# Picking more source rows with one-hot matmuls instead of gathers in two edge passes

### Which function is being tuned?

```python
def ccorr(a, b):
    fa = jnp.fft.rfft(a, axis=-1)
    fb = jnp.fft.rfft(b, axis=-1)
    return jnp.fft.irfft(jnp.conj(fa) * fb, n=d, axis=-1)

def comp_layer(x, edge_index, edge_type, rel, w_in, w_out, w_loop, ...):
    def direction(idx, etype, W):
        row, col = (idx[0], idx[1])
        norm = compute_norm(row, col, n)
        m = ccorr(x[col], rel_full[etype]) @ W
        m = m * norm[:, None]
        return jax.ops.segment_sum(m, row, num_segments=n)
    in_res = direction(edge_index[:, :ne], edge_type[:ne], w_in)
    out_res = direction(edge_index[:, ne:], edge_type[ne:], w_out)
    loop_res = ccorr(x, loop_rel) @ w_loop
    out = (in_res + out_res + loop_res) * (1.0 / 3.0) + bias
    ...
x, r = comp_layer(init_emb, ..., init_rel, ...)   # 64 features in
x, r = comp_layer(x, ..., r, ...)                 # 128 features in
```

### What was edited?

In the first pass 16 groups (64 tiles) are picked by TensorE, every 11th, with three blocks beside each of nine groups in place of two beside thirteen. In the second pass, which had no picking, ten groups have three of their four tiles picked: the half of the node table in use is loaded into SBUF, split in slices into three bf16 parts by VectorE (two steps beside each of ten groups, once per half), masks for two blocks are made beside each of 13 groups, and 18 matmuls of 128 columns per group add the rows up in the free part of the seventh PSUM bank. VectorE copies the rows into the gather ring's slot. The parts lie where the first chunk of the adjacency was loaded early in the second pass; that load now waits for the last pick.

```diff
-        PICK_BLOCKS = 2
-        PICK_EVERY = 14
-        PICK_FIRST = 25
-        PICKS = 12
+        PICK_BLOCKS = 3
+        PICK_EVERY = 11
+        PICK_FIRST = 20
+        PICKS = 16
         PICK_RING = 5
         picked = [PICK_FIRST + PICK_EVERY * i for i in range(PICKS)]
+        THREES = 3
+        THREE_BLOCKS = 2
+        THREE_PARTS = 2
+        SLICE = 5
+        SLICES = BLOCKS // SLICE
+        threes_at = [[12 + 13 + 16 * i + 90 * h for i in range(5)] for h in range(2)]
+        threes = threes_at[0] + threes_at[1]
+        table_in = anew(kept_adj, 32 * CHUNKS)
...
+        class Threes:
+
+            def __init__(self, parts, room, whole, d):
+                self.whole = whole
+                self.parts = parts[0:LO, 0:3 * BLOCKS * d].rearrange("p (b s f) -> p b s f", s=3, f=d)
+                W = THREES * P
+                at = 3 * BLOCKS * d
+                self.ones = [parts[0:LO, at + u * W:at + (u + 1) * W] for u in range(PICK_RING)]
+                assert at + PICK_RING * W <= parts.shape[1]
+                self.rem = room[0:LO, 0:SLICE * d].rearrange("p (b f) -> p b f", f=d)
+                self.dst = [room[0:LO, SLICE * d + u * W:SLICE * d + (u + 1) * W] for u in range(2)]
+                self.at = 6 * BANK + BANK - THREES * d
+
+            def blocks_beside(self, g):
+
+                for i, G in enumerate(threes):
+                    begun = G - 1 - -(-BLOCKS // THREE_BLOCKS)
+                    if begun <= g < G - 1:
+                        past = THREE_BLOCKS * (g - begun)
+                        return i, range(past, min(BLOCKS, past + THREE_BLOCKS))
+                return 0, ()
+
+            def part_steps_beside(self, g):
+
+                for h in range(2):
+                    begun = 2 if h == 0 else threes_at[0][-1]
+                    past = THREE_PARTS * (g - begun)
+                    if 0 <= past < 4 * SLICES:
+                        return [4 * SLICES * h + n for n in range(past, past + THREE_PARTS)]
+                return []
...
-                    for k in range(GROUP):
+                    for k in tiles_of(g):
...
-                            if g == DEEP and beside is not None:
-                                beside(sp)
+                            if trio is not None:
+                                if g == threes[-1] + RING + AHEAD:
+                                    sp.wait_ge(pick_done.sem, BLOCKS * len(threes) + pick_done.base)
+                                    beside(sp)
+                                for h in range(2):
+                                    if g == (0 if h == 0 else threes_at[0][-1]):
+                                        if h:
+                                            sp.wait_ge(parts_made.sem, 4 * SLICES + parts_made.base)
+                                        for rows in ROWS:
+                                            sp.dma_start(trio.whole[rows, :, :], table_d[d][h * NODES:(h + 1) * NODES, :]
+                                                         .rearrange("(b p) f -> p b f", p=LO)[rows, :, :]).then_inc(table_in.sem, 16)
+                                if g + 14 - RING in threes:
+                                    i = threes.index(g + 14 - RING)
+                                    if i >= 2:
+                                        sp.wait_ge(pick_ones_made.sem, BLOCKS * (i - 1) + pick_ones_made.base)
+                                    t = threes[i] * GROUP
+                                    sp.dma_start(trio.dst[i % 2], dst_d.rearrange("(a t) p -> a (t p)", a=1)[:, t * P:(t + THREES) * P]
+                                                 .to_broadcast([LO, THREES * P])).then_inc(dsts_in[i % 2].sem, 16)
...
+                        def slice_step(n):
+
+                            h, at = n // (4 * SLICES), n % 4
+                            blocks = slice(n // 4 % SLICES * SLICE, (n // 4 % SLICES + 1) * SLICE)
+                            whole, parts = trio.whole[:, blocks, :], trio.parts[:, blocks, :, :]
+                            if n % (4 * SLICES) == 0:
+                                dve.wait_ge(table_in.sem, 32 * (h + 1) + table_in.base)
+                                if h:
+                                    dve.wait_ge(pick_done.sem, BLOCKS * len(threes_at[0]) + pick_done.base)
+                            if n >= 1:
+                                dve.wait_ge(parts_made.sem, n + parts_made.base)
+                            if at == 0:
+                                step = v.tensor_copy(parts[:, :, 0, :], whole)
+                            elif at == 1:
+                                step = v.tensor_tensor(trio.rem, whole, parts[:, :, 0, :], ALU.subtract)
+                            elif at == 2:
+                                step = v.tensor_copy(parts[:, :, 1, :], trio.rem)
+                            else:
+                                step = v.tensor_tensor(parts[:, :, 2, :], trio.rem, parts[:, :, 1, :], ALU.subtract)
+                            step.then_inc(parts_made.sem, 1)
+
+                        def three_ones(i, b):
+
+                            n = i * BLOCKS + b
+                            if b == 0:
+                                dve.wait_ge(dsts_in[i % 2].sem, 16 * (i // 2 + 1) + dsts_in[i % 2].base)
+                            if n >= PICK_RING:
+                                dve.wait_ge(pick_done.sem, n - PICK_RING + 1 + pick_done.base)
+                            h = threes[i] // (GROUPS // 2)
+                            v.tensor_scalar(trio.ones[n % PICK_RING], trio.dst[i % 2], float(-LO * (b + h * BLOCKS)), part[0:LO, :],
+                                            ALU.add, ALU.is_equal).then_inc(pick_ones_made.sem, 1)
+
+                        def three_rows(i):
+
+                            rows = gx[fetched.index(threes[i]) % DEEP][:, 0:THREES, :].rearrange("p g f -> p (g f)")
+                            summed_at = psum[:, trio.at:trio.at + THREES * d]
+                            dve.wait_ge(pick_done.sem, (i + 1) * BLOCKS + pick_done.base)
+                            v.tensor_copy(rows, summed_at).then_inc(pick_out.sem, 1)
+                            dve.wait_ge(pick_out.sem, 2 * i + 2 + pick_out.base)
+                            v.memset(summed_at, 0.0).then_inc(pick_out.sem, 1)
...
+                            if trio is not None:
+                                for n in trio.part_steps_beside(g):
+                                    slice_step(n)
+                                i, blocks = trio.blocks_beside(g)
+                                for b in blocks:
+                                    three_ones(i, b)
+                                if g + 1 in threes:
+                                    three_rows(threes.index(g + 1))
...
+                        def three(i, b):
+
+                            n = i * BLOCKS + b
+                            if b == 0:
+                                pe.wait_ge(parts_made.sem, 4 * SLICES * (threes[i] // (GROUPS // 2) + 1) + parts_made.base)
+                            if b == 0 and i:
+                                pe.wait_ge(pick_out.sem, 2 * i + 1 + pick_out.base)
+                            pe.wait_ge(pick_ones_made.sem, n + 1 + pick_ones_made.base)
+                            for k in range(THREES):
+                                for s in range(3):
+                                    mm = nc.tensor.matmul(psum[:, trio.at + k * d:trio.at + (k + 1) * d],
+                                                          trio.ones[n % PICK_RING][:, k * P:(k + 1) * P],
+                                                          trio.parts[:, b, s, :], start=False, stop=False, skip_group_check=True)
+                            mm.then_inc(pick_done.sem, 1)
...
+                                if u == 0 and trio is not None and g + 1 in threes:
+                                    pe.wait_ge(pick_out.sem, 2 * threes.index(g + 1) + 3 + pick_out.base)
...
+                            if trio is not None:
+                                i, blocks = trio.blocks_beside(g)
+                                for b in blocks:
+                                    three(i, b)
...
+            def tiles_of(g):
+
+                return range(THREES, GROUP) if picks is None and g in threes else range(GROUP)
...
-            edge_pass(d, summed[:, :, 0, :] if T == 1 else summed[:, 0, :, :], rel_parts, gx, middle_f32, beside, fetched, picks)
+            trio = Threes(threes_room[0], threes_room[1], summed[:, 1, :, :], d) if threes_room is not None else None
+            edge_pass(d, summed[:, :, 0, :] if T == 1 else summed[:, 0, :, :], rel_parts, gx, middle_f32, beside, fetched, picks, tiles_of, trio)
...
+                           threes_room=(adj_first[:], y1_room[:]),
```

(26 more changed lines are left out.)

### What did one profiled run look like?

One profiled execution on the slowest core, in us unless ns is written; L12 is line 12 of the kernel. 1 busy time (PEld: TensorE's weight loads), 2 busy tenths in 40 slices (PEclk: granted clock), 3 DMA queues, 4 the chain that ended last, 5 costly groups with the idle time before them and its releaser, 6 DMA issues.

```text
span 3108.3 us, 46194 instructions
## 1 busy us (share of the span) xinstructions
PE 2069.8 (67%) x13832; PEld 1635.7 (53%) x13833; DVE 1783.6 (57%) x4420; ACT 1337.6 (43%) x3335; POOL 1952.8 (63%) x1982
## 2 busy tenths in 40 slices
PE   1068877688585776777667776566666666666667
PEld 0056544344343776667666665355554554554544
DVE  7989999877633644444444433454444454444453
ACT  5289987201111644445344443443333443333322
POOL 0677777503325777777777773677777777777700
PEclk9565676588795666666666655787677777777778
DMA  1000000292002322222222221532222232232272
GB/s 39 1 1 2 2 2 1 43 199 32 6 11 64 78 61 57 58 57 58 60 59 57 58 50 31 138 94 78 78 78 77 77 80 77 78 77 77 62 169 56
DMA packets 173480, 185.13 MB, mean 60 GB/s; under 512 B 67812, under 2 KB 145504, under 8 KB 172489
## 3 DMA queue, kind: packets, MB, share of 16 engines
q1 hardware_dynamic: 103159, 102.78, 14.6%
q0 software_dynamic: 63424, 76.90, 10.2%
q10 hardware_dynamic: 6656, 2.40, 0.3%
HBM read 154.91 MB, written 27.01 MB: 59 GB/s over the span
## 4 chain that ended last, share of the span: by engine, by line
POOL 35%; DVE 21%; PE 18%; issue 17%; DMA 3%; ACT 2%; DVEq 1%; PEldq 0%; ACTq 0%; SPq 0%; PEld 0%; POOLq 0%
POOL adj_again_middle L1704 35%; DVE adj L695 5%; DVE oh_dst L724 4%; PE psum L1207 4%; PE psum L1884 3%; DMA adj_again_middle<-gather_table,gidx_s 3%; PE psum L1935 3%; DVE adj_again_middle L1791 2%; PE psum L1203 2%; DVE runs L459 1%; ACT sq_src L663 1%; DVE rank L468 1%; PE psum L1461 1%; ACT oh_src L675 1%; DVE adj L619 1%
## 5 line engine op out<-in xcount | busy, mean ns | idle before, releaser
L1704 POOL DMA_INDIRECT adj_again_middle<-gather_table,gidx_s x1520 | 1484.1, 976 | 541.1 <-issue 454.1
L1749 ACT ACTIVATE adj_again_middle<-cst,lo_s 128x125 f32<-128x125 f32 x1664 | 527.2, 388 | 1035.8 <-PE psum L1935 1030.9
L1791 DVE TENSOR_TENSOR adj_again_middle<-adj_again_middle,psum 128x256 f32<-128x256 f32 x1176 | 442.6, 417 | 913.6 <-DMA adj_again_middle<-gather_table,gidx_s 393.7
L1935 PE MATMUL psum<-adj_again_middle,oh_s 128*125 x3328 | 692.7, 360 | 169.3 <-DVE adj_again_middle L1854 150.1
L1884 PE MATMUL psum<-rel_parts,oh_t 128*128 128x96 bf16 (+1 forms) x4704 | 545.3, 279 | 359.8 <-DVE adj_again_middle L1791 213.4
L1935 PEld LDWEIGHTS psum<-adj_again_middle,oh_s 128*125 128x125 f32 x3328 | 609.5, 264 | 214.1 <-issue 204.6
L1884 PEld LDWEIGHTS psum<-rel_parts,oh_t 128*128 128x128 bf16 x4704 | 414.6, 123 | 456.8 <-issue 222.1
L302 POOL DMA_INDIRECT sorted_edges<-rec,row_i x392 | 391.3, 998 | 213.3 <-issue 127.2
L770 PE MATMUL psum<-oh_dst,oh_src 128*125 128x300 bf16 (+2 forms) x784 | 326.5, 506 | 80.4 <-DVE oh_dst L724 62.0
L1753 ACT ACTIVATE oh_s<-adj_again_middle,cst 128x500 f32<-128x500 f32 x416 | 296.1, 712 | 13.6
L770 PEld LDWEIGHTS psum<-oh_dst,oh_src 128*125 128x125 bf16 x784 | 150.7, 192 | 184.8 <-issue 85.6
(11 more groups left out here) (422 smaller groups left out, 1666.2 us busy)
## 6 DMA issues: line engine op xcount, KB each, us to landing
tb<-sorted_types SPq DMA_DIRECT2D x392, 128.0 KB, 3.1
adj_again_middle<-gather_table,gidx_s POOLq DMA_INDIRECT x1520, 2.5
adj_saved<-adj SPq DMA_DIRECT2D x6, 2734.4 KB
adj_again_middle<-adj_saved SPq DMA_DIRECT2D x3, 2734.4 KB
sorted_edges<-rec,row_i POOLq DMA_INDIRECT x392
adj_again_last<-adj_saved SPq DMA_DIRECT2D x2, 2734.4 KB
adj_again_middle<-sorted_dsts SPq DMA_DIRECT2D x12, 250.0 KB
adj_again_first<-adj_saved SPq DMA_DIRECT2D x1, 2734.4 KB
```

Of the source, the lines that this page charges most:

```text
L1704: nc.gpsimd.indirect_dma_start(gx[q % DEEP][:, k, :], None, table_d[d], bass.IndirectOffsetOnAxis(ap=gidx_s[:, t:t + 1], axis=0),).then_in ...
L1749: sq = nc.scalar.activation(sq_s[:, k, :], iota[:, 0:LO], ACT.Square, bias=lo_s[:, t:t + 1], scale=-1.0)
L1791: mul = v.tensor_tensor(part_prod[:, u * SUB:(u + 1) * SUB, s, :].rearrange("p g (a f) -> p g a f", a=2), rows[:, :, s * d // 2:(s + 1) * ...
L1935: mm = nc.tensor.matmul(psum[0:LO, bass.ds((buckets[n] - less) * d, d)], oh_s[j % OH_S][:, k, :], prod[:, bass.ds(tiles[n] * d, d)], start ...
```

### How long did it take before?

| | |
|---|---|
| time, median of 3 runs | 3106.79 us (3106.48 to 3116.82) |
| profiled execution | 3110.1 us, span 3108.3 us |
| first edge pass, gathers | from 954.6 us |
| second edge pass, last gather | 2952.5 us |
| busy over the span | PE 67%, DVE 57%, ACT 43%, POOL 63% |
| chain that ended last, by engine | POOL 35%, DVE 21%, PE 18%, issue 17%, DMA 3% |
| granted TensorE clock, mean | 0.706 of full speed |

### Faster or slower?

The edit saved 1.4% of the run time.

The changed kernel takes 3068.51 us, median of 3 runs (3067.77 to 3069.78), against 3106.79 us before: 38 us or 1.2% by the medians. The ratio is put at 0.9863 with a 95% interval of 0.984 to 0.9886, which is 1.4% or 43 us; the interval holds both, and the kernel is faster clear of the noise. The profiled executions have spans of 3068.0 us and 3108.3 us, 40 us apart.

What follows compares the result with a forecast made beforehand. GpSimd's gathers were taken to bound both edge passes: 46 fewer at 1.275 us save 58.7 us, giving 3048 us. With 10 us taken off the gain for a full ring, 3058 us was expected, between 3045 and 3100.

Steps and rivals of the forecast that it cites:

- The main cause of the gain: Both edge passes: GpSimd's row gathers bind at 1.275 us each, so 46 removed gathers save 58.7 us.
- nearly all of 20: First pass: 16 gathers removed; TensorE's loaded groups about fit the gathers' 918 us, so nearly all of 20 us is gained.
- TensorE's room: Second pass, loaded groups: chain of 6.8 us on the slow clock, about 5.5 at mean clock 0.74, against a 5.6 us budget.
- A TensorE that idles less: Second pass: TensorE should hold the higher clock, where the chain is estimated at 4.2 us a group.
- the strongest way to the other side: Second pass: clock stays low, chain takes 6.3 us or more, 130 x 0.7 us outweighs the gathers, about 3130 us; slower 0.15.
- the deduction: Both passes: 10 us taken off the gain for stretches where the ring of fetched rows runs full.
- VectorE's masks: Second pass, loaded groups: two masks, about 0.75 us, run beside TensorE's chain.
- the late load of the adjacency: Adjacency load, now late: put off the path that sets the end.

### Why was the prediction right in the time and wrong in one step?

The change replaced 46 of 1520 row gathers by one-hot matmuls; 3058 us were predicted, between 3045 and 3100, and 3068.5 were measured.

The main cause of the gain was named: GpSimd's gathers bind both edge passes, and a gather taken away is worth its whole pace of some 1.27 us. With the 46 gathers dropped and nothing put in their place the kernel took 3049.3 us, 58.6 us less by the ratio; the prediction had 58.7 us. The changed kernel kept 37.6 us of that in its gathers, 14.0 us in the first pass, where nearly all of 20 had been counted, and 23.6 us in the second.

TensorE's room was judged rightly in direction. The added picking was estimated at 2.3 us per second-pass group at 1.2 GHz and measured 2.05 us, and 1.17 us at 2.4 GHz. A TensorE that idles less was expected to hold the higher clock: the mean grant in 2200 to 2400 us rose from 0.74 to 0.88 of full speed. That the chain was not what cost time is shown by the run that left out most of the picking matmuls: it took 3071.9 us (ratio 0.987 against 0.9863). So the strongest way to the other side, a chain that sets the second pass, did not come; its price was given as about 3130 us, where its own 130 x 0.7 us on top of 3048 make 3139.

The step that failed is the deduction. It took 10 us off "for stretches where the ring runs full", and it let VectorE's masks run beside the rest at no price. The ring of fetched rows never ran full: no gap between gathers inside a pass exceeded 0.32 us, 0.30 being the ordinary one, and in the second pass VectorE was done with a slot's rows at least 38 us before the next gather into it. The gain was cut by about 22 us instead, because VectorE's added operations lengthen the gathers that start while they run, and the sum of halves holds gathers up for longer in all: with equal counts they are busy 5.2 us longer in the first pass and 16.9 us in the second than with the gathers merely dropped. With the masks made two columns wide, and all matmuls and loads kept, the gathers' mean fell from 988 to 959 ns in the first pass and from 994 to 970 in the second, and the kernel took 3040.2 us, against 3068.5. In the other direction, 392 masks of 384 columns from a list in SBUF, added to the kernel before, lengthened the second pass's gathers by 16.6 us and the time by 0.66%; from a list in PSUM they lengthened them by 2.6 us. That the time came within 10.5 us of the forecast is therefore in part luck: the 10 us taken off for a stall that did not occur covered about half of a loss that was not in the forecast.

The sign could be read before the change. The gathers' median there was 944 ns and the mean 976, so something lengthened some of them: 75 of 784 in the second pass took over 1 us, 60 of them among the 72 that started during VectorE's sum of the product's halves, whose operands all lie in SBUF, and none of the 531 that started with VectorE idle or within 0.14 us of its operation's end. The first pass had node masks already: 36 of the 45 gathers that started during one took over 1 us, and they lost 7.0 us over 300 masks, 0.023 us a mask. By this price the 350 added masks would be 8 us, an estimate; the changed kernel's second pass has 9.5 us over 250 masks, 0.038 us each, to which the split of the table and the sum add.

The Trainium skill, "SBUF — State Buffer", section "Who interferes with whom", says that VectorE and GpSimd share one pair of SBUF ports as an exclusive lock: VectorE takes it in its two-port modes, which copy, cast and tensor_scalar can enter when their operands meet certain conditions, and, against a GpSimd operation that reads SBUF, with two SBUF inputs. A gather reads its index list (gidx_s in the rows) from SBUF. The traces agree with a lock: all 153 long gathers of the changed kernel's second pass started during a VectorE operation from SBUF to SBUF and ended 0.81 to 0.83 us after it, and of the 148 that started during an added mask that reads PSUM none was long. The casts of the split did not hold a gather up: eight started during one and none was lengthened. That it is this lock, rather than another limit of SBUF access, and what sets the casts apart, no run here isolates.

What the late load of the adjacency would cost was put at nothing, and nothing of it shows: from the last gather's start to the end of the span it is 155.8 us before (2952.5 to 3108.3) and 156.0 after (2912.0 to 3068.0).

### What carries over to other kernels?

Where an indirect DMA issued by GpSimd sets the pace, price each operation that is added on VectorE by what it does to the gathers that start while it runs, not by whether VectorE has time for it; here added masks and subtractions from SBUF to SBUF took back 22 of 59 us, masks about 0.04 us each, while the casts cost the gathers nothing. The mean of the binding operation against its median, and what runs when its long instances start, tell this in the trace before. A source in PSUM spares the gathers, but the operation is longer (613 against 443 ns) and may bind elsewhere.

### What was not expected of the hardware?

A gather's 0.94 us of GpSimd became up to 1.46 us when it started during a VectorE sum, mask or subtraction that touches only SBUF, though the two engines exchange no signal there. It then ended 0.81 to 0.83 us after that operation; an operation that VectorE began later did not lengthen it (none of 111).

TensorE's granted clock rose with its load and bought no time: the run without most of the picking matmuls had a mean of 0.683 over the span, the changed kernel 0.771, at nearly the same time (3071.9 and 3068.5 us).
